# A conditioned attention and MLP block on eight cores: key and value products as three fp32r terms, the last low-rank factor by feature halves

**Trace summary.** How to read it: one execution, slowest core, us unless ns; L and a number is a source line. 1 busy time by engine, 2 the same in 40 slices (tenths; PEclk the granted TensorE clock), 3 DMA queues, 4 the chain that set the end, 5 groups by cost and what they waited for, 6 DMA issues and landing times.

```text
span 122.3 us, 1896 instructions; the slowest of 8 cores (120.0 to 122.3 us)
## 1 busy us (share of the span) xinstructions
PE 108.5 (89%) x708; PEld 79.2 (65%) x708; DVE 59.5 (49%) x132; ACT 58.4 (48%) x124; POOL 13.2 (11%) x26
## 2 busy tenths in 40 slices
PE   0159969996999999999997999999999999999990
PEld 0057423341546768877786888788888888888860
DVE  1170011000111999758389999293486648262521
ACT  4502010037302789965658769694999044412000
POOL 7000000000003393000016003040000000000000
PEclk9999999999679999889999999999999999999999
DMA  2899999999999980000000000000000040000004
GB/s 84 225 280 322 301 339 331 330 339 352 350 324 350 339 301 21 5 5 0 0 0 0 5 0 0 0 0 0 0 0 0 5 172 0 0 0 0 3 0 172
DMA packets 4088, 15.15 MB, mean 124 GB/s; under 512 B 472, under 2 KB 488, under 8 KB 3696
## 3 DMA queue, kind: packets, MB, share of 16 engines
q1 hardware_dynamic: 4080, 15.04, 37.4%
HBM read 13.99 MB, written 1.05 MB: 123 GB/s over the span
## 4 chain that ended last, share of the span: by engine, by line
PE 70%; DMA 16%; SPq 8%; DVE 3%; issue 1%
DMA stream<-cond_w 16%; SPq L349 6%; PE ps_q L990 6%; PE ps_c L974 6%; PE ps_q L818 6%; PE ps_q L820 6%; PE ps_q L819 6%; PE ps_c L818 6%; PE ps_c L819 6%; PE ps_c L820 6%; PE ps_q L852 3%; PE ps_c L1015 2%; PE ps_c L962 2%; PE ps_q L1054 2%; PE ps_q L891 2%; PE ps_c L1000 2%
## 5 line engine op out<-in xcount | busy, mean ns | idle before, releaser
L510 ACT ACTIVATE x_sb<-ps_q,head_sb 128x512 f32<-128x512 f32 x16 | 11.0, 689 | 11.4 <-PE ps_q L820 11.4
L725 DVE TENSOR_TENSOR gelu_lo<-x_sb,gelu_hi 128x512 fp32r<-128x512 f32 x16 | 11.6, 724 | 7.1 <-ACT x_sb L510 6.1
L397 POOL TENSOR_TENSOR stream<-stream,film_sb 128x512 f32<-128x512 f32 x8 | 10.0, 1265 | 34.5 <-DVE stream L715 30.6
L891 PE MATMUL ps_q<-stream,hid 128*32 128x256 f32 x128 | 12.8, 528 | 1.0 <-DMA stream<-cond_w 1.0
L818 PE MATMUL ps_q<-h_hi,w_hi 128*128 128x512 f32 x32 | 13.0, 405 | 0.0
L820 PE MATMUL ps_q<-h_lo,w_hi 128*128 128x512 f32 x32 | 12.5, 391 | 0.0
L819 PE MATMUL ps_q<-h_hi,w_lo 128*128 128x512 f32 x32 | 12.5, 390 | 0.0
L820 PE MATMUL ps_c<-gelu_lo,w_hi 128*128 128x512 f32 x32 | 12.4, 389 | 0.0
L818 PE MATMUL ps_c<-gelu_hi,w_hi 128*128 128x512 f32 x32 | 12.4, 389 | 0.0
L819 PE MATMUL ps_c<-gelu_hi,w_lo 128*128 128x512 f32 x32 | 12.4, 389 | 0.0
L891 PEld LDWEIGHTS ps_q<-stream,hid 128*32 128x32 f32 x128 | 4.3, 143 | 7.3 <-issue 4.5
(11 more groups left out here) (128 smaller groups left out, 182.6 us busy)
## 6 DMA issues: line engine op xcount, KB each, us to landing
stream<-cond_w SPq DMA_DIRECT2D x16, 512.0 KB, 16.0
stream<-mlp_w SPq DMA_DIRECT2D x2, 1024.0 KB, 21.0
x_sb<-x_t SPq DMA_DIRECT2D x1, 1024.0 KB, 12.5
film_raw<-film SPq DMA_DIRECT2D x2, 512.0 KB, 19.1
out_t<-gz SPq DMA_DIRECT2D x4, 256.0 KB, 2.1
qk_sb<-qk_t SPq DMA_DIRECT2D x1, 512.0 KB, 19.0
vp_in_sb<-v_t_proj SPq DMA_DIRECT2D x1, 512.0 KB, 19.1
head_sb<-cond_head SPq DMA_DIRECT2D x1, 306.0 KB, 5.3
```

Of the source, the lines that this page charges most:

```text
L397: pool.tensor_tensor(per_seq(to), per_seq(x1[c]), of_film(f, 0, c), ALU.mult).then_inc(gain_done[f], 1)
L510: act.activation(gelu_f[:, n % UR, :], u_slot[n % UR][:, :], ACT.Gelu, bias=cols["mlp_b1"][:, j:j + 1]).then_inc(gelu_done, 1)
L725: dve.tensor_tensor(gelu_lo[:, n % UR, :], gelu_f[:, n % UR, :], f32(gelu_hi[:, n % UR, :]), ALU.subtract).then_inc(gelu_lo_done, 1)
L891: last = pe.matmul(factor_ps[m][32 * g:32 * g + 32, :], hid[:, k, odd, :], w2c_sb(m)[:, k, odd, g, :], start=False, stop=ends)
```

**Starting point.**

| | us |
|---|---|
| median of 3 runs | 125.28 (125.05 to 126.35) |
| profiled execution | 124.07 |
| its span, slowest core | 122.3 (cores 120.0 to 122.3) |
| TensorE (PE) busy | 108.5 (89%) |
| VectorE (DVE) busy | 59.5 (49%) |
| ScalarE (ACT) busy | 58.4 (48%) |
| GpSimd (POOL) busy | 13.2 (11%) |

**Computes.**

```python
# part 1: a low-rank mixer whose factors come from the conditioner
h = gelu((layernorm(cond) * ln_g + ln_b) @ W1 + b1)      # 128 x 256
w = h @ W2 + b2                                          # W2: 256 x 8192 -> a1, bb1, a2, bb2, each B x 256 x 8
y = einsum('btd,bdr->btr', x, a1);  y = einsum('btr,bdr->btd', y, bb1)
y = gelu(y)
y = einsum('btd,bdr->btr', y, a2);  y = einsum('btr,bdr->btd', y, bb2)
x = y + x
# part 2: attention and MLP, each behind rmsnorm and FiLM
def film(x, cond, w, b):
    scale, shift = split(cond @ w + b, 2)
    return x * (1 + scale) + shift
h = film(rmsnorm(x, norm1_w), cond, film1_w, film1_b)
Q, K, V = h @ q_w + q_b, h @ k_w + k_b, h @ v_w + v_b
attn = softmax(Q @ K^T / 16);  x = x + (attn @ V) @ proj_w + proj_b
h = film(rmsnorm(x, norm2_w), cond, film2_w, film2_b)
x = x + gelu(h @ mlp_w1 + mlp_b1) @ mlp_w2 + mlp_b2      # hidden width 1024
```

**Change tried.** Five things change. (1) Keys and values become three fp32r terms: `g`, `vp` and the first norm's output `h1` are split into high and low parts, with new ScalarE steps (`high_h1`) and VectorE steps (`g_low`, `vp_low`, `low_h1`); the value product has 258 columns instead of 257. (2) The last quarter of W2 is laid out by output-feature halves: three pieces of 512 KB and two of 256 KB; each half is multiplied, evacuated, reordered and taken from rank on its own, and `mixed` adds each half. (3) The FiLM tables are made by two operations over the whole table instead of four over a quarter. (4) The second chunk's first mean square sums its two tiles on TensorE instead of VectorE. (5) The lists of steps are reordered on ScalarE, VectorE and TensorE, and the keep_busy calls go from four of two products each to one of two and two of one; the splits of the MLP weights partly move later.

```diff
-        BY_HALVES = (1, 2)
+        BY_HALVES = (2, 2)
@@ sync: loads
-            for m in range(4):
+            for m in range(3):
...
+            for n in range(3):
+                sp.dma_start(last_rows(n // KT, n % KT), w2c_pairs_d[n]).then_inc(pairs_in[n], 16)
+            for odd in range(2):
+                sp.dma_start(last_rows(KT - 1, KT - 1, odd), w2c_ends_d[odd]).then_inc(ends_in[odd], 16)
@@ scalar
+            def high_h1(c):
+                act.wait_ge(h_done[0], c + 1)
+                act.activation(in_pair(h_hi, c), h1[c], ACT.Copy).then_inc(h1_hi_done, 1)
+            def factor_half(h):
+                act.wait_ge(factor_mm, 4 + h)
+                act.activation(b_rows[:, h * P:(h + 1) * P], last_ps[h], ACT.Copy).then_inc(factor_out, 1)
@@ vector
-                for k in range(KT):
-                    dve.tensor_scalar(film[f][:, 0, k, :], film_ps[f][:, 0, k, 0:B], film_b1[f][:, k:k + 1],
-                                      weight[:, k:k + 1], ALU.add, ALU.mult).then_inc(film_done[f], 1)
-                    dve.tensor_scalar(film[f][:, 1, k, :], film_ps[f][:, 1, k, 0:B],
-                                      film_b[f][:, KT + k:KT + k + 1], None, ALU.add).then_inc(film_done[f], 1)
+                dve.tensor_tensor(film[f][:, :, :, :], film_ps[f][:, :, :, 0:B], per_batch(film_add[f]),
+                                  ALU.add).then_inc(film_step[f], 1)
...
+                dve.tensor_tensor(film[f][:, :, :, :], film[f][:, :, :, :], per_batch(film_mul[f]),
+                                  ALU.mult).then_inc(film_done[f], 1)
-            def mixed(c):
-                dve.wait_ge(z_mm[1], 1)
+            def mixed(c, h):
+                dve.wait_ge(z_mm[1], h + 1)
                 dve.wait_ge(x_in, 16)
-                dve.tensor_tensor(flat(x1[c]), ps_c[c][:, :], flat(x_t[:, c]), ALU.add).then_inc(x1_done, 1)
+                dve.tensor_tensor(x1[c][:, h, :], half(ps_c[c], h), x_t[:, c, h, :],
+                                  ALU.add).then_inc((x1_half, x1_done)[h], 1)
+            def low_h1(c):
+                dve.wait_ge(h1_hi_done, c + 1)
+                dve.tensor_tensor(in_pair(h_lo, c), h1[c], f32(in_pair(h_hi, c)), ALU.subtract).then_inc(h1_lo_done, 1)
@@ tensor
+            def last_factor(h, k):
+                for odd in range(2):
...
+                    for g in range(R // 2):
+                        last = pe.matmul(last_ps[h][32 * g:32 * g + 32, :], hid[:, k, odd, :],
+                                         w2c_last[:, h, k, odd, g, :], start=False, stop=ends)
+            def order_half(h):
+                pe.wait_ge(factor_out, 4 + h)
+                if h == 0:
+                    pe.wait_ge(gz_done, NCH)
+                else:
+                    pe.wait_ge(x1_half, NCH)
+                pe.matmul(half_ordered_ps[h], chunk_order[:, :], b_rows[:, h * P:(h + 1) * P], start=True,
+                          stop=True).then_inc(b_ordered, 1)
             def keys(c):
-                pe.wait_ge(g_done, 1)
-                pe.wait_ge(h_done[0], c + 1)
+                pe.wait_ge(g_lo_done, 1)
+                pe.wait_ge(h1_hi_done, c + 1)
+                hi, lo = in_pair(h_hi, c), in_pair(h_lo, c)
                 for e in range(KT):
                     for k in range(KT):
-                        last = pe.matmul(half(ps_c[c], e), g_sb[:, k, e * P:(e + 1) * P], h1[c][:, k, :],
-                                         start=(k == 0), stop=(k == KT - 1))
+                        for g in (g_hi, g_lo):
+                            pe.matmul(half(ps_c[c], e), g[:, k, e * P:(e + 1) * P], hi[:, k, :],
+                                      start=(k == 0 and g is g_hi), stop=False)
+                    if e == 0:
+                        pe.wait_ge(h1_lo_done, c + 1)
+                    for k in range(KT):
+                        last = pe.matmul(half(ps_c[c], e), g_hi[:, k, e * P:(e + 1) * P], lo[:, k, :],
+                                         start=False, stop=(k == KT - 1))
             def values(c):
...
-                        last = pe.matmul(v_ps[c][j], h1[c][:, k, j * P:(j + 1) * P], vp_sb[:, k, :],
-                                         start=(k == 0), stop=(k == KT - 1))
+                        last = three(v_ps[c][j], hi[:, k, j * P:(j + 1) * P], lo[:, k, j * P:(j + 1) * P], vp_hi[:, k, :],
+                                     vp_lo[:, k, :], start=(k == 0), stop=(k == KT - 1))
@@ tensor: the list of steps
-            factor(3, 0, 0)
             a_transpose(1)
             pe.wait_ge(const_done, 1)
             keep_busy(2)
-            factor(3, 0, 1)
+            last_factor(0, 0)
             to_rank(1)
-            factor(3, 1, 0)
-            keep_busy(2)
-            factor(3, 1, 1)
-            keep_busy(2)
-            order_b(1)
+            last_factor(0, 1)
+            order_half(0)
+            keep_busy(1)
+            last_factor(1, 0)
+            from_rank_half(0)
+            last_factor(1, 1)
+            keep_busy(1)
+            order_half(1)
             film_products(0)
-            from_rank(1)
+            from_rank_half(1)
...
             score_products(3)
-            pe.wait_ge(v_out, TT * (NCH - 1))
-            keep_busy(2)
+            attend(2)
             up(0)
```

More of the change, by code:

```diff
@@ L39 @@
 HT = H // P
-VC = D + 1
+VC = D + 2
 NP = 2
@@ L61, in build_program @@
     b2_d = head_d[P * HEAD + B * D:].rearrange("(r m d) -> r m d", r=R, m=4)
-    w2c_d = dram("cond_w2", [4, KT, 2, P, R // 2, D])
+    quarter = KT * 2 * P * (R // 2) * D
+    w2c_all = dram("cond_w2", [4 * quarter])
+    w2c_d = w2c_all[0:3 * quarter].rearrange("(m k o p n) -> m k o p n", m=3, k=KT, o=2, p=P)
+    w2c_pairs_d = w2c_all[3 * quarter:4 * quarter].rearrange("(x p n) -> x p n", x=2 * KT, p=P)
+    w2c_ends_d = w2c_all[4 * quarter - quarter // 4:].rearrange("(o p n) -> o p n", o=2, p=P)
     qk_d = dram("qk_t", [P, 2, KT, D])
@@ L122, in build_program @@
         film_rows = [sb(f"film_rows{f}", [P, P]) for f in range(2)]
-        film_b1 = [sb(f"film_b1_{f}", [P, KT]) for f in range(2)]
+        film_add = [sb(f"film_add{f}", [P, 2, KT]) for f in range(2)]
+        film_mul = [sb(f"film_mul{f}", [P, 2, KT]) for f in range(2)]
         x_t = sb("x_sb", [P, NCH, KT, C])
@@ L132, in build_program @@
         eps_rms = sb("eps_rms", [P, 1])
-        g_sb = sb("g_sb", [P, KT, D])
-        vp_sb = sb("vp_sb", [P, KT, VC])
+        g_hi, g_lo = [sb(f"g_{part}", [P, KT, D], F32R) for part in ("hi", "lo")]
+        vp_hi, vp_lo = [sb(f"vp_{part}", [P, KT, VC], F32R) for part in ("hi", "lo")]
         qb_rep = sb("qb_rep", [P, KT, P])
@@ L203, in build_program @@
         ordered_ps = ps_c[NCH - 1][:, 0:D]
+        half_ordered_ps = [ps_c[NCH - 1][:, h * C:h * C + P] for h in range(2)]
         cond_ps = ps_q[1][:, 0:KT * B]
         hidden_ps = ps_q[1][:, 0:KT * B]
-        factor_ps = [ps_q[2 + m % 2][:, 0:D] for m in range(4)]
+        factor_ps = [ps_q[2 + m % 2][:, 0:D] for m in range(3)]
+        last_ps = [ps_q[3][:, 0:P], ps_q[1][:, D:D + P]]
         film_rows_ps = [ps[:, 0:P] for ps in (ps_q[1], ps_c[NCH - 1])]
@@ L221, in build_program @@
         x_in = sem("x_in")
-        w2c_in = [[[sem(f"w2c_in{m}_{k}_{odd}") for odd in range(2)] for k in range(KT)] for m in range(4)]
+        w2c_in = [[[sem(f"w2c_in{m}_{k}_{odd}") for odd in range(2)] for k in range(KT)] for m in range(3)]
+        pairs_in = [sem(f"w2c_pair_in{n}") for n in range(3)]
+        ends_in = [sem(f"w2c_end_in{odd}") for odd in range(2)]
         film_in = [sem(f"film_in{f}") for f in range(2)]
@@ L240, in build_program @@
         g_mm = sem("g_mm")
-        g_done = sem("g_done")
-        vp_done = sem("vp_done")
+        g_done = sem("g_hi_done")
+        g_lo_done = sem("g_lo_done")
+        vp_done = sem("vp_hi_done")
+        vp_lo_done = sem("vp_lo_done")
+        h1_hi_done = sem("h1_hi_done")
+        h1_lo_done = sem("h1_lo_done")
         vp_mm = sem("vp_mm")
@@ L253, in build_program @@
         film_turned = [sem(f"film{f}_turned") for f in range(2)]
+        film_step = [sem(f"film{f}_step") for f in range(2)]
         film_done = [sem(f"film_done{f}") for f in range(2)]
@@ L387, in _ @@
             pool.memset(ones_f[:, :], 1.0).then_inc(memset_done, 1)
+            for f in range(2):
+                pool.memset(film_mul[f][:, 1, :], 1.0).then_inc(memset_done, 1)
             def gain(f, c):
@@ L519, in _ @@
             act.preload_act_table_set("natural_log_exp_and_others")
-            factor_evacuate(3)
-            ordered_evacuate(1)
+            factor_half(0)
+            ordered_half(0)
+            factor_half(1)
+            ordered_half(1)
             square(0, 0)
@@ L526, in _ @@
             square(0, 2)
+            vp_evacuate()
             high(0, 0)
+            high_h1(0)
+            high(0, 1)
+            inv_rms(0, 1)
+            high(0, 2)
             square(0, 3)
[L529 to L532, removed]
-            high(1, 0)
```

(151 more changed lines are left out.)

104 lines of the change are left out of this document (62 added, 42 removed).

**After the run.** The kernel now needs 0.6% less time.

| | before | after |
|---|---|---|
| median, 20 runs each | 125.09 us | 124.44 us |
| ratio, 95% interval | | 0.994 (0.9916 to 0.9964) |
| profiled execution | 124.07 us | 124.85 us |
| its span, slowest core | 122.3 us (core 7) | 123.1 us (core 1) |
| TensorE busy | 108.5 us | 102.9 us |

The change gains 0.6%, some 0.75 us. Ratios here are taken from the undisturbed executions of each kernel alone, so a ratio is not always the quotient of two medians. The two profiled executions stand the other way round, since executions of one kernel differ by more than the change: when the last weights land, and when the granted clock falls to 0.50 in the first 40 us, moves a core's end by up to 3 us. So whole spans can't be compared here; stages can: attention and MLP repeat to 0.03 us from core to core at full clock.

What follows compares the result with a forecast made beforehand. It took TensorE to bound the kernel from the landing of the last conditioner weights to the end. Its terms summed as 125.3 - 3.9 - 1.3 + 0.4 + 1.0 + 1.5 = 123.0 us, range 120.6 to 125.6.

Steps and rivals of the forecast that it cites:

- the main saving: Key and value products, eight blocks: three fp32r terms as 96 passes take 11.5 us instead of 15.4 us, -3.9 us.
- The other terms: All besides key and value products: fillers -1.3, mean square +0.4, last quarter by halves +1.0, waits for inputs +1.5 us.
- The last factor (the last quarter of the conditioner's weight) by halves: Last quarter: twice as many narrow products, and reordering waits with under 1 us of TensorE work as cover, +1.0 us.
- two filler products fewer in the same stretch, The two filler products dropped ahead of the MLP: Part of four filler products fewer, priced at 0.64 us for two, -1.3 us for all four.
- The wait for the four sums of the first half: Last quarter: the second half's reordering waits for four VectorE additions of about 0.4 us each, within the +1.0 us.
- The mean square by halves: One mean square goes by halves and takes 0.87 instead of 0.43 us, +0.4 us.
- The waits for normalized and split inputs: Around 65 us, with VectorE already busy and given more lows, the quicker TensorE waits for inputs, +1.5 us.
- The MLP only starts earlier: The MLP, some 49 us of full TensorE, only starts earlier.
- The strongest rival: VectorE limits 43 to 70 us, TensorE's saving turns into waits, first MLP tiles 1.5 us later: 126.8 us; slower by over 1% 0.13.

**Why the prediction was wrong.**

Forecast were 123.0 us, a gain of 2.3 us on the 125.3 us it started from, and a chance of 0.66 for more than 1%; measured was 124.44 against 125.09 us, a gain of 0.6% (0.36 to 0.84%), some 0.75 us.

**The step that failed is the size of the main saving.** The prediction said that the key and value products shrink from 15.4 to 11.5 us, by 3.9 us. They shrink by 2.3 us. On a core at full clock the eight blocks, counted from the start of one product to the start of the next, take 14.7 us in fp32 and 12.3 us in three terms; counted in passes alone, a block takes 1.73 and 1.43 us, which gives 2.4 us. The forecast mixed the two counts: the 15.4 us were shares of the chain, with the gaps at the changes to other products and, on that core, with stretches at a granted clock of 0.81 to 0.84, and from them it took 96 bare passes of 0.12 us. The bare pass was right to 1%. The low clock makes up 0.7 us of the difference, the gaps that the three-term blocks have too 0.8 us. The blocks at a low clock look like this in the kernel before, core 7 (window, busy of the engines, granted clock third from the end):

```profile
50.00:52.00 2.00, 2.00 (x9) 1.70 (x9) 1.70 (x3) 2.00 (x6) 0.00 (x0) 0.84 0.03 8
```

Four of its eight cores had such readings between 50 and 56 us, and paid 0.6 to 0.8 us; none of the forty cores in the five profiles with three-term keys and values had them there, and none of the sixteen in the two with fp32 keys and values in the new order of steps. So it is not the three terms alone that keep them away. Whether the measured 0.75 us owes anything to that is open: the stages at full clock alone give 0.4.

**The other terms.** Together they were forecast at +1.6 us, and by the stages they come to about +1.8 us, so the miss of the main term shows almost whole in the time; that they add up so well is partly luck.

- The last factor (the last quarter of the conditioner's weight) by halves was forecast at +1.0 us, with two filler products fewer in the same stretch at -0.64, so +0.4 us. From the last product of factor a2 to the end of the product from rank the median core takes 9.5 instead of 9.05 us, +0.5. But the cores of the kernel before wait 0.4 to 1.3 us for weights in this stretch, all but one; that one takes 8.14 us, and against it the change costs 1.4 us, or 2.0 us with the fillers counted. The hand-off waits of the halves now stand where the waits for loads stood. The forecast knew nothing of the waits for loads, so its size is right by luck. The wait for the four sums of the first half was named and is there with 0.64 us.
- The mean square by halves was forecast at +0.4 and is 0.43 us.
- The waits for normalized and split inputs were forecast at +1.5 us. They are 0.6 us in the setup, behind a split, and 0.7 us before the third chunk's probabilities (1.63 against 0.91 us), 1.3 in all; but the second is there with fp32 keys and values too, so it comes with the new order of steps and not with the splits.
- The two filler products dropped ahead of the MLP, forecast at -0.64 us, give 0.45 us: the changed kernel with fp32 keys and values takes 5.54 us with and 5.09 us without them from the last chunk's keys to the first MLP product.
- The MLP only starts earlier, as forecast: 46.24 against 46.27 us.
- The strongest rival, VectorE as the limit in the middle, is true for the setup of the first keys and the softmax of the third chunk, and not for the whole.

**Main cause of the outcome.** Three terms in place of fp32 are a small saving, 2.3 us over the eight key and value products, and other stretches give most of it back. Between the first keys and the MLP the change gains 1.93 us. In the setup between the product from rank and the first keys (fused weights, bias rows, first mean squares) it loses 1.06 us: 0.6 us because VectorE splits the value weights before it evacuates the bias rows, for which TensorE waits, and 0.43 us for the extra mean square. From the last product of factor a2 to the end of the product from rank it loses 0.5 us on the median core, to the hand-offs of the two halves. Moving that evacuation ahead of the split, and nothing else, brought the setup from 7.96 to 7.36 us and the kernel to 0.9901 (0.9859 to 0.9942) of the time before, where the sum of the stages says 0.992. With the last quarter of the conditioner's weight whole again the setup took 8.81 us and the kernel 1.0008 (0.9964 to 1.0051) of the time before: in this order of VectorE's steps the halves are what keeps the change from being worth nothing, since they let VectorE add the first half of x while TensorE still works on the second. With whole sums and the bias rows first nothing was measured. That the clock falls after TensorE's longest wait, as on one of the eight cores of the changed kernel, is not shown to have kept the gain small: with fillers in the wait all eight cores of the profiled execution kept 1.00, and the ratio was 0.9984 (0.9941 to 1.0027).

**VectorE beside GpSimd.** In the wait for the third chunk's probabilities two small VectorE steps run while GpSimd multiplies by the FiLM gain. The subtraction after the row maximum takes 0.78 us beside a GpSimd step that runs from 64.32 to 65.36 us, and 0.16 us in the other three chunks; the normalization takes 1.12 us beside the next one, from 66.47 to 67.51 us, and 0.29 us in the first two chunks. Only the first is new: in the kernel before, the subtraction came ahead of the GpSimd step and took 0.16 us, and the normalization took 1.16 us beside it. The 0.6 us of the subtraction is nearly the 0.7 us by which the wait grew; no run moved the steps apart to test it. The timelines of the changed kernel, core 1, first GpSimd (POOL), then VectorE:

```profile
64.32 1.04 POOL L431 TENSOR_TENSOR stream<-stream,film_sb 128x512 f32<-128x512 f32 x1 [16.69 <-DVE stream L787]
66.47 1.04 POOL L431 TENSOR_TENSOR stream<-stream,film_sb 128x512 f32<-128x512 f32 x1 [1.11 <-DVE stream L787]
```

```profile
58.40 0.16 DVE L770 TENSOR_TENSOR neg_max<-peak,query_term 128x2 f32<-128x2 f32 x1
...
64.60 0.78 DVE L770 TENSOR_TENSOR neg_max<-peak,query_term 128x2 f32<-128x2 f32 x1
...
66.54 1.12 DVE L778 TENSOR_TENSOR stream<-stream,row_inv 128x128 f32<-128x128 f32 x1
```

The kernel before, core 7, GpSimd and VectorE:

```profile
63.77 1.04 POOL L397 TENSOR_TENSOR stream<-stream,film_sb 128x512 f32<-128x512 f32 x1 [16.91 <-DVE stream L715]
```

```profile
63.79 1.16 DVE L706 TENSOR_TENSOR stream<-stream,row_inv 128x128 f32<-128x128 f32 x1
```

The Trainium skill, page GPSIMD Engine Reference, section Specifications, says that GpSimd shares its SBUF interfaces with VectorE, which contend when a VectorE instruction has two SBUF inputs. The trace agrees: both slow steps read two tensors in SBUF, and they end 0.02 and 0.15 us after the GpSimd step beside them.

**What to carry to other kernels.**

Take both sides of a saving from the same count: bare passes against bare passes, or start to start against start to start, and on a core whose granted clock is full in that stretch. When a matmul is made cheaper by splitting its operands, look for the short vector step that other products wait for and that now stands behind the splits; moving one evacuation ahead of one split was worth 0.6 us here, nearly as much as the whole change. Before you price a new wait, look whether the same stretch already waits for a load, which it may only replace. Where executions of a kernel differ by more than the change, compare stages between two landmarks that hang on no load: they repeated to 0.03 us while spans moved by 3 us.

**What the runs showed of the hardware.**

An fp32 product of 256 columns took 0.43 us, shown as two records of 0.216 us (eight in 1.73 us), and an fp32r pass of 256 columns, with a weight load of 128 x 128 for every pass, stepped at 0.12 us (twelve in 1.43 us), about half of the 0.23 us of 512 columns. So three fp32r terms cost 0.36 us against 0.43 us for one fp32 product, 17% less.

With fp32 keys and values in the new order of steps, cores in pairs (0 and 1, 6 and 7) fell to a reading of 0.81 0.8 to 1.7 us before the MLP, core 7 after four us of full work at 1.00, and kept it to the end: 53.4 us of MLP instead of 46.2, while cores 2, 3 and 5 of the same execution stayed at 1.00. Spans of 129 us and more came in four of five executions of that kernel and in two of four with fillers ahead of the MLP; in the 20 of the changed kernel no core took over 126 us. It is not fp32 alone, though: with three-term keys and values and the last quarter whole, two cores took over 129 us at a mean clock of 0.92 in one of ten executions. The reading is neither of the two levels, 0.50 and 1.00. The Trainium skill, page TensorE: Matmul & The Clock Gate, Part 1, describes a peak-current limiter that holds 13/16 of the clock, which is 0.81, on a whole die once three of its cores run dense matmuls. The value agrees with the trace; that a whole die is held does not agree with the profiled execution, in which two cores of each die were held. In two others of this kernel all eight cores had mean clocks of 0.89 to 0.92. Why the fp32 products bring it on so often in this order, and why it is seldom in the kernel before, is open.
